# Fused attention stage: one fold on GpSimd and a wider sum on VectorE; the attention matrices made and scaled within slice 4

**Trace summary.** One profiled execution on the slowest core, in us unless ns is written; L12 is line 12 of the kernel. 1 busy time (PEld: TensorE's weight loads), 2 busy tenths in 40 slices (PEclk: granted clock), 3 DMA queues, 4 the chain that ended last, 5 costly groups with the idle time before them and its releaser, 6 DMA issues. The chain is left out here.

```text
span 1538.4 us, 30292 instructions
## 1 busy us (share of the span) xinstructions
PE 1206.7 (78%) x8231; PEld 943.1 (61%) x8231; DVE 1006.7 (65%) x2612; ACT 768.4 (50%) x1833; POOL 791.4 (51%) x863
## 2 busy tenths in 40 slices
PE   4789999999999966900039765777999999988997
PEld 3566666666666655900039733445888878767885
DVE  7987788877787749388977678786333333332338
ACT  4677777777777731367745353110333333332331
POOL 4788888888888834400026363001355554544440
PEclk9999999999999975555569897568999999998998
DMA  7343344443444325560000002304669789999977
GB/s 246 103 145 113 109 142 138 136 130 109 129 131 143 118 92 169 191 232 0 0 1 0 0 0 75 119 2 193 169 111 273 167 221 262 270 266 262 263 166 273
DMA packets 92025, 218.05 MB, mean 142 GB/s; under 512 B 15200, under 2 KB 15456, under 8 KB 87328
## 3 DMA queue, kind: packets, MB, share of 16 engines
q1 hardware_dynamic: 73440, 172.17, 32.6%
q0 software_dynamic: 18496, 44.78, 14.8%
HBM read 125.29 MB, written 91.62 MB: 141 GB/s over the span
## 5 line engine op out<-in xcount | busy, mean ns | idle before, releaser
L1689 POOL DMA_INDIRECT xg<-normed,token_of x79 | 77.6, 982 | 235.3 <-DVE slot_weight L2152 115.9
L2133 DVE TENSOR_TENSOR xt_lo<-bank,xt_hi 128x512 fp32r<-128x512 f32 x89 | 61.5, 691 | 178.0 <-ACT xt_hi L1940 178.0
L1696 POOL DMA_INDIRECT routed<-out_sb,comb x79 | 125.4, 1588 | 78.2 <-DMA routed<-out_sb,comb 58.2
L1806 PE MATMUL bank<-ring_hi,xt_hi 128*128 (+1 forms) x356 | 149.7, 420 | 12.7 <-SPq L1626 10.5
L1806 PE MATMUL bank<-ring_hi,xt_lo 128*128 (+1 forms) x356 | 142.2, 399 | 0.0
L1806 PE MATMUL bank<-ring_lo,xt_hi 128*128 (+1 forms) x356 | 141.0, 396 | 0.0
L694 DVE TENSOR_REDUCE nmax<-bank 128x1 f32<-128x512 f32 x128 | 88.0, 687 | 74.7 <-PE bank L435 73.9
L598 POOL TENSOR_TENSOR halves<-eq 128x256 f32<-128x256 f32 x128 | 105.9, 827 | 58.7 <-ACT eq L557 58.6
L1922 ACT ACTIVATE silu<-bank 128x256 f32<-128x256 f32 x95 | 36.6, 385 | 196.9 <-PE bank L1806 196.9
L608 POOL TENSOR_TENSOR pq_sb<-eq,rq 128x512 f32<-128x512 f32 x128 | 133.5, 1043 | 0.0
L1224 PE MATMUL bank<-pre,y 128*128 128x128 f32 x128 | 17.9, 285 | 142.1 <-DVE y L1283 142.1
(11 more groups left out here) (349 smaller groups left out, 3595.5 us busy)
## 6 DMA issues: line engine op xcount, KB each, us to landing
ring_hi<-w_hi SPq DMA_DIRECT2D x18, 1536.0 KB, 8.2
ring_lo<-w_lo SPq DMA_DIRECT2D x18, 1536.0 KB, 13.1
w_hi<-piece_hi SPq DMA_DIRECT2D x80, 256.0 KB, 2.1
w_lo<-piece_lo SPq DMA_DIRECT2D x80, 256.0 KB, 2.4
piece<-in_wgu SPq DMA_DIRECT2D x64, 256.0 KB, 3.7
routed<-zeros SPq DMA_DIRECT2D x34, 256.0 KB, 3.0
comb<-routed SPq DMA_DIRECT2D x32, 256.0 KB, 4.9
ct<-in_ctx_kv SPq DMA_DIRECT2D x16, 256.0 KB, 3.6
```

Of the source, the lines that this page charges most:

```text
L1689: G.indirect_dma_start(xg[:, j % 4, :], None, normed, bass.IndirectOffsetOnAxis(index, 0)).then_inc(xg_loaded[j % 4], 16)
L1696: G.indirect_dma_start(routed[a % 2], bass.IndirectOffsetOnAxis(row_to[:, a:a + 1], 0), out_sb[:, a % 3, :], None, compute_op=ALU.add).the ...
L1806: last = nc.tensor.matmul(gu_bank[n % 2][:, :].rearrange("p (r m i) -> p r m i", r=1, m=2), v[:, c, :], w[:, :, :, c, :], start=(c == 0 an ...
```

**Starting point.**

| | kernel before |
|---|---|
| profiled execution, its own time | 1540.22 us |
| its span in the trace | 1538.4 us |
| busy over the span: TensorE matmul, VectorE, ScalarE, GpSimd | 1206.7, 1006.7, 768.4, 791.4 us |
| busy from 346 to 378 us (32 us of the first stage): the same four | 29.29, 25.88, 24.71, 27.65 us |
| granted TensorE clock in that stretch | 1.00 |
| sum of a head over 512 values (mx, L701), mean of one | 680 ns |
| second fold on GpSimd (quarters, L602), mean of one in 250 to 500 us | 459 ns |
| mean of one scaling of aT (L685), two to a tile | 419 ns |

**Reference program.**

```python
qh = jnp.einsum('bcn,oc->bon', q, Wq).reshape(b, HEADS, DIM_HEAD, -1)
kh = jnp.einsum('bcn,oc->bon', k, Wk).reshape(b, HEADS, DIM_HEAD, -1)
vh = jnp.einsum('bcn,oc->bon', v, Wv).reshape(b, HEADS, DIM_HEAD, -1)
qh = jax.nn.softmax(qh, axis=-2) * SCALE          # over the 64 values of a head
kh = jax.nn.softmax(kh, axis=-1)                  # over the 512 positions
context = jnp.einsum('bhdn,bhen->bhde', kh, vh)
out = jnp.einsum('bhde,bhdn->bhen', context, qh)
out = jnp.einsum('bcn,oc->bon', out.reshape(b, HIDDEN, -1), Wo) + bo[None, :, None]
norm = jnp.maximum(jnp.sqrt(jnp.sum(out * out, axis=1, keepdims=True)), 1e-12)
x = x + tanh(g_xattn[0]) * (out / norm * g * np.sqrt(DIM))
```

**Change tried.** GpSimd folds a head's 64 exponentials once, to 32 values, and the second fold to 16 is gone; VectorE sums 32 values instead of 16. TensorE's 32 small matmuls of the attention matrices move from the end of slice 4 to its head, ahead of the key projection. VectorE scales them in slice 4 instead of slice 5, behind that slice's nmax and ahead of its mx. VectorE's small copy of ss in slice 3 moves from the end of the slice to the place behind nmax.

```diff
--- before.py
+++ after.py
@@ -165,7 +165,6 @@
         aT_ready = sem("aT_ready")
         o_done = sem("o_done")
         half_summed = sem("half_summed")
-        quarters_ready = sem("quarters_ready")
         sq_ready = sem("sq_ready")
         ssq_done = sem("ssq_done")
         ss_copied = sem("ss_copied")
@@ -259,8 +258,7 @@
             g_sb = sa("g_sb", [P, HD])
             aT = sa("aT", [P, 2, HC, C])
             sq = sa("sq", [P, N])
-            halves = sa("halves", [P, HEADS, D // 2])
-            quarters = sa("quarters", [P, 2, HEADS, D // 4])
+            folded = sa("folded", [P, 2, HEADS, D // 2])
             piece = sa("piece", [P, 2, N])
             piece_hi = sa("piece_hi", [P, 2, N], f32r)
             piece_lo = sa("piece_lo", [P, 2, N], f32r)
@@ -413,6 +411,19 @@
                                                  start=True, stop=False)
                                 nc.tensor.matmul(pq[s % 2][:, :], sy[:, parity, b, c * P:(c + 1) * P], wql[:, :],
                                                  start=False, stop=True).then_inc(qp_done, 1)
+                            if s == 4 and real(t, 0, 8):
+
+                                at_least(pe, gsb_done, t)
+                                at_least(pe, kv_copied, t + 1 if not isinstance(t, int) else min(t + 1, T))
+                                at_least(pe, ss_copied, t - 1)
+                                nc.tensor.sem_inc(passed)
+                                for h in range(HEADS):
+                                    d = C * (h % 2)
+                                    for i in range(2):
+                                        r = slice(C * i, C * i + C)
+                                        last = nc.tensor.matmul(po[(1 + parity + i) % 2][d:d + C, h // 2 * C:(h // 2 + 1) * C],
+                                                                g_sb[r, h * D:(h + 1) * D], mt[r, h, :], start=True, stop=True)
+                                last.then_inc(aT_done, 1)
                             between = s in (1, 2, 3, 4)
                             if real(t, s, 0) and between:
                                 pe.wait_ge(sctx_ready, j + 1)
@@ -447,19 +458,6 @@
                                     last = nc.tensor.transpose(tr[:, h * P:(h + 1) * P],
                                                                pq_sb[:, (s - 3) % 4, h * P:(h + 1) * P], ident)
                                 last.then_inc(p_turned, 1)
-                            if s == 4 and real(t, 0, 8):
-
-                                at_least(pe, gsb_done, t)
-                                at_least(pe, kv_copied, t + 1 if not isinstance(t, int) else min(t + 1, T))
-                                at_least(pe, ss_copied, t - 1)
-                                nc.tensor.sem_inc(passed)
-                                for h in range(HEADS):
-                                    d = C * (h % 2)
-                                    for b in range(2):
-                                        r = slice(C * b, C * b + C)
-                                        last = nc.tensor.matmul(po[(1 + parity + b) % 2][d:d + C, h // 2 * C:(h // 2 + 1) * C],
-                                                                g_sb[r, h * D:(h + 1) * D], mt[r, h, :], start=True, stop=True)
-                                last.then_inc(aT_done, 1)
                             if s >= 5 and real(t, 0, -8):
                                 (prep, prep2, prep3)[s - 5](t + 1, 1 - parity)
                             if s >= 5 and real(t, 0, 8):
@@ -594,13 +592,9 @@
 
                                 e = eq[:, (s - 1) % 4, :].rearrange("p (h d) -> p h d", d=D)
                                 at_least(pool, eq_ready, g)
-                                at_least(pool, quarters_ready, g - 1)
-                                nc.gpsimd.tensor_tensor(halves[:, :, :], e[:, :, 0:D // 2], e[:, :, D // 2:D],
+                                at_least(pool, rq_ready, g - 2)
+                                nc.gpsimd.tensor_tensor(folded[:, (s - 1) % 2, :, :], e[:, :, 0:D // 2], e[:, :, D // 2:D],
                                                         ALU.add).then_inc(half_summed, 1)
-                                at_least(pool, half_summed, g)
-                                at_least(pool, rq_ready, g - 2)
-                                nc.gpsimd.tensor_tensor(quarters[:, (s - 1) % 2, :, :], halves[:, :, 0:D // 4],
-                                                        halves[:, :, D // 4:D // 2], ALU.add).then_inc(quarters_ready, 1)
                             if real(t, s, 2):
                                 k = (s - 2) % 4
                                 at_least(pool, rq_ready, g - 1)
@@ -693,8 +687,11 @@
                                 dve.wait_ge(kp_done, g + 1)
                                 nc.vector.tensor_reduce(nmax[:, s:s + 1], pk[:, :], AX, ALU.max,
                                                         negate=True).then_inc(kmax_ready, 1)
-                            if s == 5 and real(t, 0, 8):
+                            if s == 4 and real(t, 0, 8):
                                 attention(t, parity)
+                            if s == 3 and real(t, 0, 16):
+                                at_least(dve, ssq_done, t - 1)
+                                nc.vector.tensor_copy(at(ss, t - 2), po[parity][:, 0:2 * NC]).then_inc(ss_copied, 1)
                             if real(t, s, 0):
                                 dve.wait_ge(qp_done, g + 1)
                                 logits = pq[s % 2][:, :].rearrange("p (h d) -> p h d", d=D)
@@ -706,8 +703,8 @@
                                                         mx[:, s % 2, :].unsqueeze(2).broadcast_to([P, HEADS, D]),
                                                         ALU.subtract).then_inc(qsub_done, 1)
                             if real(t, s, 1):
-                                at_least(dve, quarters_ready, g)
-                                own.link(nc.vector.reduce_sum(sumq[:, k, :], quarters[:, (s - 1) % 2, :, :], axis=AX))
+                                at_least(dve, half_summed, g)
+                                own.link(nc.vector.reduce_sum(sumq[:, k, :], folded[:, (s - 1) % 2, :, :], axis=AX))
                                 at_least(dve, p_ready, g - 4)
                                 nc.vector.reciprocal(rq[:, k, :], sumq[:, k, :]).then_inc(rq_ready, 1)
                             if real(t, 0, -8):
@@ -721,9 +718,6 @@
                                     low_ctx(t + 1, 1 - parity, (s - 5) // 2)
                             if s == 0 and real(t, 0, 0) and not (isinstance(t, int) and t == 0):
                                 prep_kv(t)
-                            if s == 3 and real(t, 0, 16):
-                                at_least(dve, ssq_done, t - 1)
-                                nc.vector.tensor_copy(at(ss, t - 2), po[parity][:, 0:2 * NC]).then_inc(ss_copied, 1)
                             if isinstance(t, int) and t == 0:
 
                                 if s < 7:
```

**Predicted.** TensorE, the busiest engine in the first stage, loses time to waits. A net 0.1 to 0.2 us a tile, 2 us over 15 tiles, plus one for less contention, took 1539 to 1536 us, between 1525 and 1546.

**After the run.** Run time stayed within half a per cent, down by 0.46%.

| | before | with the change |
|---|---|---|
| median of 18 runs each | 1542.64 us (1535.94 to 1547.22) | 1536.21 us (1527.16 to 1545.59) |
| profiled execution, its span | 1538.4 us | 1533.8 us |
| start of the last query projection of the first stage | 537.75 us | 533.49 us |
| a tile of the first stage, tiles 3 to 13, mean | 32.54 us | 32.08 us |
| GpSimd busy over the span | 791.4 us | 737.4 us |

The ratio is 0.9954, with a 95% interval of 0.9941 to 0.9968: the kernel became 0.46% faster, 7 us of 1542.64. In the two traces 4.3 of the 4.6 us between the spans had been gained by the end of the first stage. That is 0.28% of 1540 us, a little less than the interval of the ratio allows (0.32% at the least); where the rest of the 7 us lies, the traces don't show. With 18 runs the median of before is 3.8 us above that of its first three, so differences are taken from the ratios.

The account below looks back on a forecast made before the run.

Parts of the forecast that it names:

- The wait for the scaled matrices goes, 0.8 us a tile.: TensorE's wait for aT in slice 5 ends because the matrices are scaled a slice earlier: 0.8 us a tile.
- The small matmuls fill about 0.5 us of the wait in slice 4.: The 32 small matmuls fill about 0.5 us of TensorE's wait ahead of L447 in slice 4.
- GpSimd's dropped fold is off the path.: GpSimd drops a fold in every slice, read as off the path that sets the end.
- less contention: Less contention between GpSimd and VectorE was given one more us of gain over the whole kernel.
- The sum grows to 0.41 us.: VectorE's sum grows from 278 ns to an estimated 0.41 us.
- The 1.0 us of scaling ahead of mx delays qs, eq, ekT and so the turning of pq_sb in slice 5.: VectorE's 1.0 us scaling stands ahead of mx and qs of slice 4, delaying eq, ekT and TensorE's L447 in slice 5.
- How long that delay is.: In slice 5, L447 begins about 1.1 us later and L400 behind it 0.3 us later.
- the 0.50 us won in slice 6: In slice 6 the late eq comes 0.3 us earlier, and the wait there of about 0.5 us goes.
- The sum.: Net gain 0.1 to 0.2 us a tile, 2 us over 15 tiles, plus one for less contention: 3 us.
- The way to the other side: VectorE and ScalarE chain in slices 4 and 5 is 0.5 us longer, ending at 1545 us; chance of slower 0.28.

Follow-up runs that it names:

- the move alone: Kernel before with attention matrices made at the head of slice 4 and scaled in that slice, both GpSimd folds kept; 1536.25 us, ratio 0.9964.
- the fold alone: Kernel before with a single GpSimd fold and VectorE's sum over 32; matmuls, scaling and copy of ss left in place; 1540.78 us, ratio 1.0004.

**Why the prediction was nearly right, and where it was off.**

The main cause of the measured gain of 0.46% is that the attention matrices are made and scaled one slice earlier, together. With the move alone the kernel's ratio was 0.9964 and the tile 32.12 us, of 32.54 before and 32.08 with both parts. With the fold alone it was 1.0004 (0.9989 to 1.0019), and with TensorE's matmuls at the head of slice 4 but the scaling left in slice 5 it was 0.9987, with the wait for the matrices back at 5.6 us in 250 us, where it had been 6.0. A run with TensorE's matmuls left at the end of slice 4 and the scaling earlier was not made. The change makes the first stage 4.3 us shorter in the traces; the rest of the 7 us by the ratio is not located.

Step by step:

- **The wait for the scaled matrices goes, 0.8 us a tile.** It did: from 250 to 500 us the changed kernel's trace has no wait of TensorE for them, where there were 6.0 us.
- **The small matmuls fill about 0.5 us of the wait in slice 4.** Right: that wait, 0.47 us ahead of the turning of pq_sb, is gone. Slice 4 fell by more, 0.88 us (4.23 to 3.35). The weight loads of the kernel before also waited 0.27 and 0.37 us at its head, in part for the key exponentials, and the matmuls now stand there. But 0.53 us of waiting turned up in slice 5, where the turning of the key exponentials waits for ScalarE to empty the bank.
- **GpSimd's dropped fold is off the path.** It was: alone it moved the end by nothing that could be measured, though GpSimd's busy time fell by 54 us with the change and VectorE's sum grew. It did end VectorE's short waits for GpSimd and, in the arrangement of the whole change, shortened VectorE's subtraction for sy from 1021 ns with the move alone to 702 ns (984 before). Added to the move it is worth 0.04 us a tile (32.12 with the move alone, 32.08 with both): slice 3 grew by 0.15 us with the fold, slices 4 and 5 fell by 0.13 and 0.05. Over 15 tiles that is 0.6 us, where the forecast gave 1 us for less contention.
- **The sum grows to 0.41 us.** Measured 408 ns.
- **The 1.0 us of scaling ahead of mx delays qs, eq, ekT and so the turning of pq_sb in slice 5.** This is the step that carried the forecast, and it holds. TensorE waits 0.95 us there, right behind ScalarE's ekT. With the scaling done behind qs, slice 5 is 1.00 us shorter (5.90 to 4.90); with it done twice, 0.66 us longer.
- **How long that delay is.** This is the term that was mis-sized. I had the turning in slice 5 start 1.1 us later and the use of the matrices, behind it, 0.3 us later. Counted from the start of slice 4, the turning starts 7.23 us in, where it was 6.49: 0.74 us later, and the use of the matrices 8.22 us in, where it was 8.29. The scaling itself costs what was forecast: from the start of nmax to that of qs VectorE takes 2.31 us instead of 1.32. But nmax of slice 4 starts 2.46 us in instead of 2.72, since the subtraction for sy ahead of it takes 0.73 us instead of 1.14 and the copy of ss has left its place between them. This gives 0.26 us back, and the forecast had nothing for it there. No run moves the copy of ss by itself. With the move alone, where that subtraction still takes 1.11 us, nmax starts 2.67 us in and the turning 7.43, 0.94 us later. The next slice then starts level with before (9.25 us after slice 4 began, 9.31 before), not 0.3 us late. So slices 4 and 5 together cost nothing, and the 0.50 us won in slice 6, which I had right, stays nearly whole, less 0.14 us in slice 3.
- **The sum.** 0.1 to 0.2 us a tile and 3 us in all were forecast; measured were 0.46 us a tile over 11 tiles, given back in part by the first two tiles (the third begins at 90.51 us instead of 89.49), 4.3 us at the stage's end and 0.46% or 7 us by the ratio. The median of 1536.21 us lies on the 1536 us forecast only because the runs of before had by then a median of 1542.64 instead of 1538.89. So the hit on the number is luck: the gain was over twice the 3 us forecast. It was inside the range.
- **The way to the other side**, a chain through VectorE and ScalarE half a microsecond longer: doing the scaling twice built such a chain, 0.66 us longer a tile, and that kernel was slower than before by 0.47%. The risk was real and its sign was right. Its price was added up wrongly, though: 0.5 us over 15 tiles is 7.5 us on top of 1536, about 1543.5 us and not 1545.

Why so little was won of the 1.7 us of waits that stood in slices 4 to 6 of a tile (0.47 and 0.46 us ahead of the turning of pq_sb, 0.73 us for the matrices), and 1.5 us of waits (0.53 and 0.95 us) stand there now: from nmax of slice 3 to that of slice 5 VectorE of the changed kernel has a single pause that the trace lists, of 0.22 us, so work put there tends to come out as a wait of TensorE in some slice. Two kernels bear this out. With the scaling done twice, slice 5 grew by 0.66 us. With the scaling done behind qs, it no longer held slice 5, and slice 6 grew by 0.90 us instead, of which some is the subtraction for sy, 0.92 us there instead of 0.69. Only 0.1 us a tile was left, and the ratio (0.9972, 0.9958 to 0.9986) is no better than that of the change. What VectorE's run is made of depends on GpSimd: with the scaling in slice 5, the subtraction for sy met GpSimd's subtraction for piece_lo and took 1.23 us; with that one cut to 8 columns it took 0.69 us and the tile fell from 32.42 to 31.95 us. In the changed kernel the earlier scaling pushes that subtraction behind GpSimd's, and it takes 0.69 us as well. So a part of the 0.34 us a tile that the earlier scaling is worth (32.42 to 32.08) may be this missed meeting and not the scaling's place as such; no run tells the two apart.

**What to carry to other kernels.**

When a step is moved ahead in an in-order engine's program, list what now stands behind it and follow each to the busiest engine: the old wait goes, and a new one of nearly the same size can open one slice away. A move on a producer and the move on its consumer belong together: the producer's move without the consumer's left the tile at 32.42 us here, where it was 32.38 to 32.41 us without either. Where an engine runs almost without a pause over several slices, a new order inside that run may only shift the wait: one slice became 1.00 us shorter and the next 0.90 us longer. Ending what stretches the run, here a meeting with another engine's instruction, took 0.47 us off the tile.

**What the runs showed of the hardware.**

VectorE's subtraction for sy (64 partitions by 512, both inputs in SBUF) takes 0.68 to 0.69 us where no GpSimd instruction runs when it begins. Begun while GpSimd's subtraction for piece_lo ran, it took 1.23 us, and GpSimd's fold of 0.73 us took 1.13 us when it began 0.15 us behind VectorE's subtraction. With GpSimd's subtraction cut to 8 of 512 columns VectorE's was back at 0.69 us, so the meeting does stretch VectorE's instruction; that it stretches GpSimd's fold is read from the durations alone. The Trainium skill, page "SBUF — State Buffer", section "Who interferes with whom", says that a VectorE instruction with two SBUF inputs contends with a GpSimd instruction that reads SBUF, and that the order of issue decides who blocks. The traces agree on both counts: in both meetings the one that began first ran at its usual length (1.29 us for GpSimd's subtraction, 0.69 us for VectorE's), and the other was stretched. VectorE's maxima and the scaling, which read PSUM, kept their 0.68 and 0.42 us (means) beside GpSimd in every kernel.

The granted clock was 1.00 from 100 to 500 us before and after, so the clock has no part in the difference of the tiles.
